# All shared-expert steps of a cross-attention + MoE kernel ahead of its routed tiles

**Profiler page.** How to read it: one execution, slowest core, us unless ns; L and a number is a source line. 1 busy time by engine, 2 the same in 40 slices (tenths; PEclk the granted TensorE clock), 3 DMA queues, 4 the chain that set the end, 5 groups by cost and what they waited for, 6 DMA issues and landing times.

```text
span 194.0 us, 3163 instructions
## 1 busy us (share of the span) xinstructions
PE 124.9 (64%) x798; PEld 112.0 (58%) x799; DVE 137.3 (71%) x381; ACT 100.8 (52%) x268; POOL 135.5 (70%) x154
## 2 busy tenths in 40 slices
PE   0044502245579129239999989998997888999700
PEld 0032200024559028139899989997996777889600
DVE  3579999999947989996988664564544433554495
ACT  3046566358589919608444565564644444565200
POOL 3246999399939998985587787777778777864200
PEclk9999999999999999957999999999999999999995
DMA  5990276699997000000031433233223333200396
GB/s 174 381 386 8 34 99 84 202 337 404 394 394 290 0 0 0 0 2 0 27 84 48 114 97 90 75 88 99 93 79 87 72 75 90 66 0 5 99 301 249
DMA packets 13468, 24.88 MB, mean 128 GB/s; under 512 B 2603, under 2 KB 7214, under 8 KB 13456
## 3 DMA queue, kind: packets, MB, share of 16 engines
q1 hardware_dynamic: 9392, 17.52, 25.3%
q0 software_dynamic: 4064, 7.22, 15.8%
HBM read 20.53 MB, written 6.16 MB: 138 GB/s over the span
## 4 chain that ended last, share of the span: by engine, by line
DVE 35%; PE 35%; issue 10%; DMA 9%; ACT 4%; POOL 4%; SPq 1%; DVEq 0%; POOLq 0%; ACTq 0%
PE bank L1044 16%; PE bank L945 4%; PE bank L1053 4%; DMA y_pairs<-mx_buf,mc_buf 4%; DMA r<-context_dram 3%; POOL r L428 3%; DVE r L667 3%; DVE x L856 2%; DVE mc_buf L675 2%; DMA lo_raw<-y_pairs 2%; PE bank L1065 2%; DVE r L625 2%; PE bank L1070 2%; PE bank L1069 2%; PE bank L1066 2%
## 5 line engine op out<-in xcount | busy, mean ns | idle before, releaser
L1044 PE MATMUL bank<-w_hi,xT_hi 128*128 (+1 forms) x94 | 35.7, 379 | 9.9 <-DVE xT_lo L693 9.9
L277 POOL TENSOR_TENSOR w_lo<-lo_raw,w_hi 128x352 fp32r<-128x352 f32 (+1 forms) x29 | 35.7, 1244 | 7.0 <-ACT stack_hi L466 6.2
L435 POOL DMA_INDIRECT y_pairs<-mx_buf,mc_buf x31 | 31.2, 1008 | 12.3 <-issue 8.8
L693 DVE TENSOR_TENSOR xT_lo<-bank,xT_hi 128x256 fp32r<-128x256 f32 x45 | 18.8, 421 | 28.8 <-ACT xT_hi L530 28.4
L428 POOL DMA_INDIRECT r<-t_rows,smalli x31 | 31.4, 1013 | 10.5 <-issue 6.6
L1044 PE MATMUL bank<-w_lo,xT_hi 128*128 (+1 forms) x94 | 31.7, 337 | 0.0
L1044 PE MATMUL bank<-w_hi,xT_lo 128*128 (+1 forms) x94 | 31.6, 336 | 0.0
L570 ACT ACTIVATE r<-bank 128x176 f32<-128x176 f32 x47 | 14.9, 318 | 25.7 <-PE bank L1044 25.7
L1044 PEld LDWEIGHTS bank<-w_hi,xT_hi 128*128 128x128 f32 x94 | 18.9, 201 | 12.4 <-DVE xT_lo L693 7.6
L872 DVE TENSOR_TENSOR r<-r,bank 128x176 f32<-128x176 f32 x47 | 15.6, 333 | 13.2 <-ACT r L570 12.4
L945 PE MATMUL bank<-ident,r 128*128 128x128 f32 x90 | 19.8, 308 | 7.3 <-ACT r L536 4.7
(11 more groups left out here) (135 smaller groups left out, 314.5 us busy)
## 6 DMA issues: line engine op xcount, KB each, us to landing
lo_raw<-weights_dram SPq DMA_DIRECT2D x18, 480.0 KB, 7.0
hi_raw<-weights_dram SPq DMA_DIRECT2D x18, 128.0 KB, 7.2
lo_raw<-y_pairs SPq DMA_DIRECT2D x8, 256.0 KB, 4.4
x<-x_dram SPq DMA_DIRECT2D x4, 256.0 KB, 4.7
r<-context_dram SPq DMA_DIRECT2D x1, 1024.0 KB, 6.1
x<-mask_dram POOLq DMA_DIRECT2D x4, 256.0 KB, 5.6
t_rows<-r SPq DMA_DIRECT2D x4, 256.0 KB, 9.9
out_dram<-x SPq DMA_DIRECT2D x3, 256.0 KB, 3.3
```

Of the source, the lines that this page charges most:

```text
L277: last = eng.tensor_tensor(w_lo[:, lo], lo_raw[:, lo], w_hi[:, hi].bitcast(F32), ALU.subtract)
L435: pool.indirect_dma_start(y_dram, bass.IndirectOffsetOnAxis(ap=dest_of[:, j:j + 1], axis=0), yo[:, j % YSLOT, :], None, bounds_check=TOPK ...
L693: v.tensor_tensor(xT_lo[:, uk % 2, :], xT_ps[uk % 2][:, 0:D], xT_hi[:, uk % 2, :].bitcast(F32), ALU.subtract).then_inc(xT_split, 1)
L1044: last = mm(up_ps[(sk + 1) % 2][:, 0:UP], a[:, x, c * P:(c + 1) * P], wt[:, bass.ds(e * row + c * UP, UP)], start=(q == 0), stop=(q == 3 * ...
```

**Starting point.**

- median of 3 runs: 197.44 us (197.14 to 199.58)
- span of the profiled execution: 194.0 us
- busy: TensorE / VectorE / ScalarE / GpSimd: 64% / 71% / 52% / 70%
- mean granted clock of TensorE: 0.968
- first routed tile's transpose: 101.60 us
- last gather, last scatter issued: 162.39 us, 179.49 us
- last addition of a shared sum (VectorE): 184.25 us

**Task.**

```python
x = x + xattn(layernorm(x), ctx, mask)        # fp8 quantise, matmul, dequantise
t = layernorm(x).reshape(-1, 256)
weights, indices = top_k(softmax(t @ gate_w.T), 2)
for e in range(16):                           # INTER = 176
    y += swiglu(t, w1[e], w3[e], w2[e]) * w_e[:, None]
z = swiglu(t, sw1, sw3, sw2)                  # shared: 2 x 176
return x + y + z
```

**Patch.**

`PRE` goes from 6 to `NT` = 8, so `N0` from 12 to 16 and `N1` from 43 to 47; `NTILE` stays 47. The pipeline has the same 47 steps: 16 shared, then 31 routed, and none behind. The constants that hang on `N0` move along: the loop of the routed tiles starts 4 steps later, VectorE's three splits of weights (`LO_STEPS`) come after steps 11 to 13 instead of 7 to 9, and gather j from 8 on waits for the same routed transpose as before, by its new number.

```diff
-PRE = 6
+PRE = NT
 N0 = PRE * NSH
 N1 = N0 + MAXT
 NTILE = N1 + (NT - PRE) * NSH
```

**Predicted.** The prediction took GpSimd, issuing a gather and a scatter per tile, to bound the routed stage. 197.44 us plus 6.8 for the later first scatter, less 1.5 given back at the end, made 202.7 us, range 200.4 to 204.8.

**Effect.** New time over old: 1.030, so slower.

The kernel after takes 204.48 us (204.15 to 204.86) where the kernel before took 197.41 us: a ratio of 1.030, 95% interval 1.024 to 1.036. That ratio is 5.9 us (4.8 to 7.1); the two medians taken by themselves lie 7.1 us apart. One of the four executions of the kernel before took 199.58 us, the other three 197.1 to 197.4. The profiled execution has a span of 202.7 us, 8.7 us more than that of before. By this the trace with the span of 194.0 us is one of about 195.8 us, an estimate, and so faster than all four timed executions: one more reason to compare stretches of the traces and not whole spans.

A forecast was written before the change was run, and what follows sets the result against it.

The forecast's parts named there:

- The pairs at the front: Shared steps ahead of the routed tiles: 3.77 us of TensorE a pair, so the first routed tile starts 7.54 us later.
- they fill no wait: At the front: the moved steps fill no wait, as the stalls on the routing tables lie ahead of them.
- The end: Behind the routed tiles: the four steps ran hidden beside last scatter and pair loads; removing them gives back 1.5 us.
- The first scatter: Scatter 0 on GpSimd: at most 118.99 instead of 111.61; +6.8 us taken, as its copy was probably earlier.
- the bound of the routed stage: Scatters 0 to 20: GpSimd's gather and scatter take 2.6 us a tile, against TensorE's 2.0, so the end follows scatter 0.
- The sum: Whole kernel: 197.44 + 6.8 - 1.5 = 202.7 us, range 200.4 to 204.8; slower by over 2% given 0.76.

The follow-up runs named there:

- second comparison: The kernel after, unchanged, timed again beside the unchanged kernel before: 204.9 us, a ratio of 1.032 (1.028 to 1.037) to 198.41 us.
- the second trace of the kernel before: The kernel before, nothing changed, profiled again when both kernels were rerun; the trace is of an execution of 199.45 us.

**Why the prediction was right, and where its terms were off.**

**The main cause.** Four shared steps, 7.55 us of TensorE, went from a place where they ran beside the last scatters and the loads to a place where 31 routed tiles wait for them. In the traces the first routed transpose comes 11.32 us after that of the sixth shared tile (the last one that both kernels have in front) instead of 3.77, the routed stage up to the last scatter then gives back 1.7 us, and what lies behind the last scatter is as long as it was (14.4 us against 14.5). That is 5.8 us, and the ratio of the times, 1.030, makes 5.9. TensorE's granted clock is 1.00 over this stretch in both traces. With two of the four steps moved the same stretch grew by 3.05 us and the time by 1.5 to 2.5 us, so the loss goes by the pair.

**The pairs at the front were forecast as 7.54 us; right.** They were read from the row of one shared pair, 3.77 us, and came at 3.77 and 3.78 us each. That they fill no wait was right too: from the sixth shared tile's transpose to scatter 0 no wait of TensorE is over 0.6 us in either trace.

**The end was said to hide the four steps, all but 1.5 us; right in the main, and measured alone.** With these steps left out altogether the kernel before took 2.1 us less (0.7 to 3.5), not 7.5. The forecast of 1.5 us given back between the last routed transpose and its copy was somewhat high: that stretch is 178.00 - 169.49 = 8.5 us before and 186.80 - 179.20 = 7.6 us after, 0.9 us less, and from the first scatter to the last one the traces show 67.88 and 66.76 us, 1.1 us less.

**The first scatter was forecast 6.8 us later; right, the last digits by a guess.** What was worked out was an upper bound of 7.4 us, and 6.8 was taken below it because the copy was probably earlier than its row said. It came 6.95 us later, counted from the sixth shared tile's transpose. The difference to 7.55 us is slack of 0.6 us: before, the copy of the first routed tile ended at 110.18 us and found GpSimd at another gather, so that the scatter came 1.43 us behind it; after, GpSimd stood waiting and took 0.82 us.

**GpSimd was named as the bound of the routed stage; that holds for a part of it only.** GpSimd issues a gather and a scatter each 2.6 us without a pause, from the first scatter to scatter 20, and TensorE, which needs 2.0 us a tile, runs ahead until ScalarE must wait for a scatter to land before it can copy. That held TensorE at 2.1 to 3.8 us a tile for the last nine transposes. But the last ten scatters go by TensorE: when the new kernel's scatters were put 11 instead of 10 tiles behind the gathers, which takes one gather out from ahead of scatter 20 (counted from 0 to 30), that scatter came 1.3 us earlier, the last one came at the same time (188.18 against 188.27 us), and the kernel took 204.51 us. The forecast was not hurt, since both the stream of issues and TensorE's tiles begin with the first routed tile and so shift together.

The profile shows scatters as about 1.0 us on GpSimd, but the ScalarE wait that counts ends 2.7 to 2.8 us after the scatter's start. The Trainium skill, "Perfetto Trace Analysis", section "DMA Instruction — SWDGE (GPSIMD)", says that the end which the profiler reports for such an instruction is the end of descriptor generation, not of the data's movement; two rows of the chains of waits, 2.68 us in the kernel before and 2.81 us in the kernel after from a scatter's start to its landing, agree.

**The sum was low.** The forecast was 197.4 + 5.3 = 202.7 us, with a range of 200.4 to 204.8; measured were 204.5 us, near the upper end. By the ratios the change costs 5.9 us, and 6.4 us in a second comparison; the medians of the first lie 7.1 us apart. Of the gap of 1.8 us between 202.7 and 204.5, 0.5 us is in the terms: 0.15 at the first scatter and 0.4 at the end. The rest is not in the stretch that the change touches. It may be spread of the part in front of it, where the sixth shared tile's transpose came at 97.8 to 98.6 us in four traces and at 100.5 to 100.9 us in four others, with either kernel in both groups; this was not settled. A rival that the later splits of weights on VectorE are the rest fell: with the splits at their old steps and all 16 shared steps ahead, the stretch from the sixth shared tile's transpose to the last scatter took 87.75 us, not less than the 87.49 of the new kernel.

**What to carry to other kernels.**

Independent work can be nearly free behind a pipeline, beside the transfers that drain it: here four steps of 7.5 us of TensorE cost about 2 us there (0.7 to 3.5). Put ahead of it, they delayed the first routed tile by 7.55 us, and the first scatter by that less 0.6 us, which GpSimd had in slack. So fill the drain first, and move work to the front only where an engine waits there. To price a move, measure the stretch between two landmarks that both kernels have on either side of it: whole spans differed by 8.7 us here where the change made 5.8.

**What the hardware showed that was not expected.**

A VectorE split of 128 x 608 that reads two operands in SBUF took 0.78 us in most of its rows, and 2.15 and 2.21 us in two traces of kernels with 12 steps ahead. In one of them, the second trace of the kernel before, GpSimd's timeline has:

```profile
100.81 0.95 POOL L428 DMA_INDIRECT r<-t_rows,smalli  x1 [0.30 <-issue]
101.78 0.96 POOL L277 TENSOR_TENSOR w_lo<-lo_raw,w_hi 128x352 fp32r<-128x352 f32 x1
102.67 1.36 POOL L282 TENSOR_TENSOR w_hi<-hi_raw,stack_hi 128x256 fp32r<-128x256 f32 x1
```

and VectorE's at the same time:

```profile
101.30 2.15 DVE L277 TENSOR_TENSOR w_lo<-lo_raw,w_hi 128x608 fp32r<-128x608 f32 x1
103.37 0.41 DVE L693 TENSOR_TENSOR xT_lo<-bank,xT_hi 128x256 fp32r<-128x256 f32 x1
```

VectorE's split ends at 103.45 us, 0.7 us after GpSimd's first subtraction is over at 102.74: the long time is about its own 0.78 us and a wait until then. GpSimd's second subtraction, which takes 0.71 to 0.79 us earlier in the kernel, then takes 1.36; it does so in the first trace of the kernel before too, where the split beside it took 0.97 us. Neither engine's row tells this as a wait; the two only show as long instructions. The Trainium skill, "SBUF — State Buffer", section "SBUF: two separate sides", says that VectorE and GpSimd share a port pair as an exclusive lock, held for a whole instruction, also against a VectorE operation with two inputs in SBUF when GpSimd's reads SBUF. The long times on either engine agree with that. The order is less plain: VectorE's split is shown from 101.30 us, 0.48 us before GpSimd's subtraction that it seems to have waited for, while GpSimd was still at a gather. That the lock is the cause was not tried by an experiment of its own.

The front of the kernel, the same instructions in all runs, differed by 3 us between executions, and the eight traces fall into two groups. In four the context arrived at 7.8 to 8.4 us (by the start of the first VectorE instruction that reads it), the granted clock from 88 to 92 us, after TensorE's long wait on the routing tables, was 0.61 to 0.84, and the sixth shared tile's transpose came at 97.8 to 98.6 us. In the other four the context arrived at 9.7 to 10.1 us, the clock in that stretch was 0.50, and the transpose came at 100.5 to 100.9 us. What decides between them is not shown.
